# Attention steps of a pipelined attention + mixture-of-experts kernel in new positions, and one exponential as a power on GpSimd

**Trace summary.** One profiled execution on the slowest core, in us unless ns is written; L12 is line 12 of the kernel. 1 busy time (PEld: TensorE's weight loads), 2 busy tenths in 40 slices (PEclk: granted clock), 3 DMA queues, 4 the chain that ended last, 5 costly groups with the idle time before them and its releaser, 6 DMA issues. The chain is left out here.

```text
span 684.3 us, 14574 instructions
## 1 busy us (share of the span) xinstructions
PE 566.8 (83%) x3454; PEld 435.6 (64%) x3454; DVE 422.3 (62%) x1992; ACT 401.9 (59%) x1123; POOL 271.4 (40%) x334
## 2 busy tenths in 40 slices
PE   4666573999999999999899999989898999999800
PEld 2333341677777777878677787767676778888600
DVE  3889898767777767767777777666341222222156
ACT  5877664667575757667575657566353444444336
POOL 3012244054544544353545535353474322332244
PEclk9987976799999999999999999999999999999955
DMA  4543764465657666766666666666566688767588
GB/s 151 173 145 114 209 226 140 121 151 147 155 152 154 157 152 148 166 148 152 148 150 159 157 156 144 150 159 162 137 158 140 168 223 219 158 164 157 114 273 226
DMA packets 78718, 110.82 MB, mean 162 GB/s; under 512 B 9632, under 2 KB 43552, under 8 KB 78640
## 3 DMA queue, kind: packets, MB, share of 16 engines
q1 hardware_dynamic: 61152, 89.43, 44.9%
q0 software_dynamic: 17488, 20.47, 18.8%
HBM read 82.98 MB, written 26.88 MB: 161 GB/s over the span
## 5 line engine op out<-in xcount | busy, mean ns | idle before, releaser
L834 PE MATMUL bank<-arena 128*128 128x256 f32 (+1 forms) x852 | 223.3, 385 | 0.9 <-ACT arena L653 0.9
L813 PE MATMUL bank<-gu_wide,xT_buf 128*128 x568 | 177.4, 434 | 1.1 <-ACT xT_buf L648 0.6
L1339 DVE TENSOR_TENSOR arena<-arena,bank 128x256 f32<-128x256 f32 (+1 forms) x213 | 82.4, 388 | 153.8 <-ACT arena L642 152.8
L642 ACT ACTIVATE arena<-bank 128x256 f32<-128x256 f32 (+1 forms) x213 | 78.1, 367 | 157.9 <-PE bank L813 157.7
L834 PEld LDWEIGHTS bank<-arena 128*128 128x128 f32 (+1 forms) x852 | 145.7, 191 | 13.2 <-ACT arena L653 1.2
L559 POOL DMA_INDIRECT expert_sum<-y_buf,meta x71 | 112.6, 1586 | 17.7 <-issue 9.1
L813 PEld LDWEIGHTS bank<-gu_wide,xT_buf 128*128 128x128 f32 x568 | 104.0, 193 | 18.3 <-issue 1.5
L500 POOL TENSOR_TENSOR ln_std<-ln_var,half 128x2 bf16<-128x2 bf16 x48 | 40.8, 849 | 170.7 <-DVE ln_var L1063 84.1
L653 ACT ACTIVATE arena<-bank 128x128 f32<-128x128 f32 (+1 forms) x426 | 94.0, 276 | 4.6 <-PE bank L822 4.6
L536 POOL TENSOR_TENSOR pace<-half 128x1 bf16<-128x1 bf16 x87 | 18.8, 216 | 183.1 <-ACT y_buf L663 133.4
L822 PE MATMUL bank<-identf,arena 128*128 128x128 f32 (+1 forms) x426 | 81.7, 273 | 3.0 <-DVE arena L1339 3.0
(11 more groups left out here) (195 smaller groups left out, 894.7 us busy)
## 6 DMA issues: line engine op xcount, KB each, us to landing
arena<-in_down_dram SPq DMA_DIRECT2D x213, 256.0 KB, 2.9
arena<-in_gate_up_dram SPq DMA_DIRECT2D x16, 512.0 KB, 4.0
tile_rows<-dispatched SPq DMA_DIRECT2D x71, 65.0 KB
work<-in_base_dram SPq DMA_DIRECT2D x32, 128.0 KB, 2.7
out_dram<-work POOLq DMA_DIRECT2D x16, 256.0 KB, 2.6
expert_sum<-y_buf SPq DMA_DIRECT2D x16, 256.0 KB, 3.8
gu_narrow<-expert_sum SPq DMA_DIRECT2D x8, 512.0 KB, 7.2
arena<-in_gate_up_dram SPq DMA_DIRECT2D x16, 176.0 KB, 3.4
```

The lines of the kernel that those rows point to most:

```text
L642: act.activation(gated[k], ps_gu[k][:, 0:w], ACT.Silu).then_inc(s_gated, 1)
L813: last = pe.matmul(ps_gu[k][:, 0:w], x[:, n % 2, q // parts], weights.rearrange("p a n -> p (a n)"), start=(q == 0), stop=(q == CHUNKS * p ...
L834: last = pe.matmul(ps_out, hT[0:size, K % 2, q, :], down_w[0:size, K % DOWN_SLOTS, q * DIM:(q + 1) * DIM], start=(k == 0 and q == 0), stop ...
L1339: dve.tensor_tensor(gated[k], gated[k], ps_gu[k][:, w:2 * w], ALU.mult).then_inc(s_h, 1)
```

**Old kernel.**

- time, median of 3 runs: 689.91 us (689.66 to 690.48)
- the profiled execution: 686.39 us, span 684.3 us, granted clock 0.939
- TensorE (PE) busy: 566.8 us, 83%
- VectorE (DVE) busy: 422.3 us, 62%
- ScalarE (ACT) busy: 401.9 us, 59%
- GpSimd (POOL) busy: 271.4 us, 40%
- GpSimd power, 128x2 bf16 (L500): 849 ns each, x48
- GpSimd scatter to the experts (L546): 1003 ns each, x64

**Task.**

```python
def attention(base):
    q, k, v = (split_heads(relu(base @ W.T + b)) for W, b in ((Wq, bq), (Wk, bk), (Wv, bv)))
    attn = softmax(einsum('bhqd,bhkd->bhqk', q, k) * scale, axis=-1)
    return relu(merge_heads(einsum('bhqk,bhkd->bhqd', attn, v)) @ Wo.T + bo)

def experts(x):
    logits = x.reshape(-1, 256) @ router_w.T
    top_v, top_i = top_k(logits, 2)
    probs = softmax(top_v)
    g, u = einsum('th,efh->etf', x, gate_w), einsum('th,efh->etf', x, up_w)
    y = einsum('etf,ehf->eth', silu(g) * u, down_w)
    return einsum('te,eth->th', combine(top_i, probs), y)

x = x + layernorm(attention(layernorm(x)))
x = x + layernorm(experts(layernorm(x)))
```

**Modification.** The steps of the attention move to other positions of the same round. On VectorE the softmax's maxima are taken per head (position 1 and 2 in place of 2), the differences move from 3 to 2, the row sums become a step of their own at 4, ahead of the quotients that stay at 6; the output bias and its statistics move from 1 to 3, the residual from 4 to 5, and its statistics from 5 to 6, behind the quotients. The routing of a batch, which was interleaved with the norm at position 0 of the next round, moves to position 11 of the round that made the logits; places move from 3 to 1, and slots and payload ("send") from 5 to 2, no longer interleaved with other work. The input's statistics move from 10 to 9, and the second projection and the values from 9 to 10. The router's exponential of the gap is no longer ScalarE's Exp, but e to the power of the gap on GpSimd. ScalarE's softmax exponential moves from 4 to 3, and the weighting of tile 0's output to ahead of position 6's activation; GpSimd's scatter comes earlier, in two halves, with the two square roots behind them. The places' PSUM moves to another bank.

```diff
-        ps_place = bank_c[:, 0:ROW_TILES * EXPERTS]
-        ps_total = bank_c[:, 128:128 + EXPERTS]
+        ps_place = bank_b[:, 0:ROW_TILES * EXPERTS]
+        ps_total = bank_b[:, 128:128 + EXPERTS]
...
+            def gap_power(b):
+                pool.wait_ge(s_gap, b + 1)
+                pool.tensor_tensor(gap_exp[:, :], euler[:, :], gap[:, :], ALU.pow).then_inc(s_gexp, 1)
+            def dispatch(b, par, t):
...
+                if has(i, 3):
+                    gap_power(i - 3)
                 if tiles and not (isinstance(m, int) and m == 0):
                     send_back(m - 1, 2)
-                if last_round(i):
-                    dispatch(i - 3, 1 - par)
-                    send_padding()
+                if has(i, 3):
+                    dispatch(i - 3, 1 - par, 0)
                 if has(i, 2):
                     root(1, i - 2)
+                if has(i, 3):
+                    dispatch(i - 3, 1 - par, 1)
+                if last_round(i):
+                    send_padding()
                 if tiles and not (isinstance(m, int) and m == 0):
                     send_back(m - 1, 3)
                 if has(i, 2):
                     root(2, i - 2)
-                if has(i, 3) and not last_round(i):
-                    dispatch(i - 3, 1 - par)
-                if has(i, 2):
...
-                after_exp = m < GROUPS_IN_ROUNDS and (n, k) in ((1, 2), (2, 0))
+                after_exp = m < GROUPS_IN_ROUNDS and (n, k) in ((1, 1), (1, 2))
                 if after_exp:
                     hidden_in(K - 2, (k + 1) % 3)
-                early = m < GROUPS_IN_ROUNDS
-                if k == 0 and j >= 2 and not (early and n == 2):
+                if k == 0 and j >= 2:
                     weighted_out(m if n >= 2 else m - 1, (n + 2) % GROUP)
-                if early and (n, k) == (1, 2):
-                    weighted_out(m, 0)
...
-                    if p == (0 if last_round(i) else 4) and has(i, 3):
-                        act.wait_ge(s_gap, i - 2)
-                        act.activation(gap_exp[:, :], gap[:, :], ACT.Exp).then_inc(s_gexp, 1)
-                    if p == 4 and has(i, 1):
+                    if p == 3 and has(i, 1):
                         act.wait_ge(s_sub, i)
                         act.activation(probs[:, :], probs[:, :], ACT.Exp).then_inc(s_exp, 1)
-                    if p == (6 if runs_tiles(m) else 4) and has(i, 0):
+                    if p == (5 if runs_tiles(m) else 4) and has(i, 0):
...
-                    if p == 8 and has(i, 2):
+                    if p == 10 and has(i, 2):
...
-                if p == (0 if last_round(i) else 2) and has(i, 3):
+                if p == (0 if last_round(i) else 1) and has(i, 3):
                     if i == LAGS:
                         pe.wait_ge(s_const, CONSTS)
                     pe.wait_ge(s_count, i - 2)
                     if has(i, 1):
-                        wait(pe, s_s, 2 * i)
+                        wait(pe, s_s, 2 * i - 1)
...
-            def softmax_maxima(i, link):
-                dve.wait_ge(s_s, 2 * i)
-                link(dve.tensor_scalar(probs[:, :], probs[:, :], SCALE_BF16, None, ALU.mult))
-                p4 = probs[:, :].rearrange("p (u n) -> p u n", u=4)
-                link(dve.tensor_reduce(sm_max[:, :], p4, AX.X, ALU.max))
+            def softmax_maxima(i, h, link):
+                dve.wait_ge(s_s, 2 * i - 1 + h)
+                p2 = probs[:, h * 2 * SEQ:(h + 1) * 2 * SEQ]
+                link(dve.tensor_scalar(p2, p2, SCALE_BF16, None, ALU.mult))
+                link(dve.tensor_reduce(sm_max[:, 2 * h:2 * h + 2], p2.rearrange("p (u n) -> p u n", u=2), AX.X, ALU.max))
...
-            def softmax_quotients(i, link, pick):
+            def softmax_sums(i, link):
...
+            def softmax_quotients(pick):
+                p4 = probs[:, :].rearrange("p (u n) -> p u n", u=4)
                 for u in range(4):
                     ins = dve.tensor_scalar(p4[:, u, :], p4[:, u, :], sm_inv[:, u:u + 1], None, ALU.mult)
                     if u < 3:
-                        pick(6 + u)
+                        pick(5 + u)
...
+            def normed(i, link):
+                dve.wait_ge(s_root[0], i + 1)
+                dve.reciprocal(ln_inv[:, 0, :], ln_std[:, 0, :]).then_inc(c_inv, 1)
+                dve.tensor_scalar(xc[:, 0, :], x[:, 0, :], ln_mean[:, 0, 0:1], None, ALU.subtract)
+                link(dve.tensor_scalar(xc[:, 1, :], x[:, 1, :], ln_mean[:, 0, 1:2], None, ALU.subtract))
+                dve.wait_ge(c_inv, i + 1)
+                dve.tensor_scalar(xc[:, 0, :], xc[:, 0, :], ln_inv[:, 0, 0:1], None, ALU.mult)
+                dve.tensor_scalar(xc[:, 1, :], xc[:, 1, :], ln_inv[:, 0, 1:2], None, ALU.mult).then_inc(s_xn, 1)
+
+            def route(par, mark, need):
+                for t in range(ROW_TILES):
+                    ins = dve.max(highest[:, t, :], logits[:, t, :])
+                mark(ins)
+                need()
+                dve.tensor_tensor(gap[:, :], highest[:, :, 1], highest[:, :, 0], ALU.subtract).then_inc(s_gap, 1)
...
+                need()
+                mark(dve.tensor_tensor(mask[:, :, :], chosen[:, :, 0, :], chosen[:, :, 1, :], ALU.add))
+                need()
+                mark(dve.tensor_tensor(count[:, 1 - par, :], count[:, par, :], mask[:, 0, :], ALU.add))
+                need()
+                dve.tensor_tensor(count[:, 1 - par, :], count[:, 1 - par, :], mask[:, 1, :], ALU.add
+                                  ).then_inc(s_count, 1)
...
+            def send_early(i, par, mark, need):
+
+                dve.wait_ge(s_placed, i - 2)
+                mark(dve.tensor_reduce(slotf[:, :, :], picked2[:, :, :, :], AX.X, ALU.add))
+                dve.wait_ge(s_gexp, i - 2)
+                mark(dve.tensor_scalar(denom[:, :], gap_exp[:, :], 1.0, None, ALU.add))
                 need()
+                mark(dve.reciprocal(prob[:, :, 0], denom[:, :]))
+                dve.tensor_copy(slot[:, par, :], slotf[:, :, :].rearrange("p t k -> p (t k)"))
+                need()
+                mark(dve.tensor_tensor(prob[:, :, 1], prob[:, :, 0], gap_exp[:, :], ALU.mult))
+                pay = payload[:, par * 4:par * 4 + 4, :]
+                mark(dve.tensor_copy(pay[:, :, DIM // 2], dest[:, :, :].rearrange("p t k -> p (t k)")))
+                need()
+                dve.tensor_copy(pay[:, :, DIM // 2 + 1].bitcast(fp32), prob[:, :, :].rearrange("p t k -> p (t k)"))
                 dve.tensor_scalar(dest[:, :, :], dest[:, :, :], SEQ, None, ALU.add).then_inc(s_slot, 1)
...
-                    if p == 0 and (has(i, 0) or has(i, 3)):
-                        if has(i, 0):
-                            wait(dve, s_xT_ps, i)
-                            wait(dve, s_y_ps, i - 1)
-                        normed_and_route(i, other, link0, mark3, need3)
-                    if p == 1 and has(i, 2):
-                        output_bias(i, link2)
+                    if p == 0 and has(i, 0):
+                        wait(dve, s_xT_ps, i)
+                        wait(dve, s_y_ps, i - 1)
+                        normed(i, link0)
+                    if p == 1 and has(i, 1):
+                        softmax_maxima(i, 0, link5)
                     if p == 2 and has(i, 1):
-                        softmax_maxima(i, link5)
-                    if p == 3 and has(i, 1):
+                        softmax_maxima(i, 1, link5)
                         softmax_differences()
-                    if p == (0 if last_round(i) else 3) and has(i, 3):
+                    if p == (0 if last_round(i) else 1) and has(i, 3):
                         places(i, link4)
-                    if p == 4 and has(i, 2):
-                        residual_sum(i, par, pair, link2, pick)
-                    if p == 5:
-                        residual_stats_and_send(i, other, link2, mark4, need4)
-                        pick(5)
-                        if has(i, 3) and not last_round(i):
-                            sent(need4)
                     if p == 1 and last_round(i):
                         send(i, other, link4)
                         assert n4[0] == SEND_LINKS, n4
-                    if p == 6 and has(i, 1):
-                        softmax_quotients(i, link5, pick)
-                    if p == 6 and not has(i, 1):
-                        for k_ in range(6, 9):
-                            pick(k_)
...
+                    if p == 3 and has(i, 2):
+                        output_bias(i, link2)
+                    if p == 2 and has(i, 3) and not last_round(i):
+                        send_early(i, other, mark4, need4)
+                    if p == 4 and has(i, 1):
+                        softmax_sums(i, link5)
+                    if p == 5 and has(i, 2):
+                        residual_sum(i, par, pair, link2, pick)
+                    if p == 6 and has(i, 1):
+                        softmax_quotients(pick)
+                    if p == 6 and not has(i, 1):
```

(151 more changed lines are left out.)

**After the run.** Faster: a run takes 2.6% less time than it did.

The changed kernel takes 670.61 us (median of 4, 669.74 to 672.57) against 689.78 us (median of 4, 687.76 to 690.48): a ratio of 0.9735, 95% interval 0.9714 to 0.9755, 19.2 us faster. The two profiled executions stand 13.8 us apart (686.39 and 672.57 us; the one of before is faster than its median, the one of after is its slowest), so what follows accounts for their 13.6 us of span; where the other 5.6 us lie, no trace shows.

What follows compares the result with a forecast made beforehand. TensorE was taken to bound the rounds with tiles. From 689.9 us, 15 us of waits for the probabilities came off, 1 us of new waits and 2 us of prologue were added: 678 us, range 668 to 689.

Steps and rivals of the forecast that it cites:

- main mechanism: Rounds with tiles: sums go to position 4 and the weighting moves, so TensorE's wait for the probabilities shrinks; about 15 of 19.1 us back.
- TensorE bounds the rounds and loses most by waiting for the probabilities: Rounds with tiles: TensorE busy 93.6% from 200 to 300 us; transposes wait 19.1 us in 12 waits for softmax quotients.
- The sums go into idle time: VectorE: row sums, cast and reciprocal, 1.66 us before the first quotient, go to position 4, into idle time.
- The weighting no longer stands ahead of an activation: ScalarE, position 5: weighting of tile 0's output leaves the place ahead of the activation for which VectorE idles 2.19 us.
- Routing leaves the stretch ahead of the quotients: VectorE: routing and the residual's statistics leave the stretch ahead of the quotients; no separate size given.
- The small waits for tile rows stay: TensorE's small waits for tile rows, 5.0 and 3.7 us, were left as they are.
- About 1 us of new waits: Small waits for tile rows: about 1 us of new ones added.
- The prologue pays 2 us: Prologue: VectorE, busy 35.88 of 40 us, gets unfilled routing and send chains and one routing more; estimated cost 2 us.
- GpSimd's power is off the path: GpSimd, round's start: the power takes about the 849 ns of its roots, off the path.
- The other way it could go: VectorE has too little room ahead of the quotients, 694 us: Too little VectorE room between positions 1 and 6: 1.6 us a round stays, 3 to 5 us added; slower 0.14.

**Why the prediction was right, and where a term was off.**

The kernel became 19.2 us faster (689.8 to 670.6 us, ratio 0.9735). The main cause is that two waits of TensorE were removed together in the twelve rounds with expert tiles, which shrank from 375.4 to 357.3 us: the wait for the softmax probabilities (13.7 us before, none after) and the wait for the rows of the next tiles, which comes up when the first is gone. First, VectorE's row sums of the softmax moved from behind a product for which VectorE sat idle into that idle time: with the sums alone put back the changed kernel took 694.4 us. Second, GpSimd's scatter of a batch to its experts moved forward, so that the next round's tile rows can be loaded in time: with the scatter alone put back it took 688.9 us. Either one undone takes back 15.6 or 16.1 us of the rounds' 18.1 us, so both are needed. That the two moves without the others would give the whole gain is not shown.

The prediction said 678 us, 7.4 us above what was measured, in a range of 668 to 689, and faster with a chance of 0.79. Its main mechanism held; some of its terms did not. Point by point:

- *TensorE bounds the rounds and loses most by waiting for the probabilities.* Right. That wait was 13.7 us in the twelve rounds; after the change none is listed there, and TensorE is busy 98.1% from 200 to 300 us, up from 93.6%. The prediction counted 19.1 us over a stretch that began in the prologue, at 110 us; the remaining 5.4 us were a single wait at the end of the prologue, which did not go (7.7 us after). So 13.7 us came back in the rounds where it expected 15.
- *The sums go into idle time.* Right, and shown both ways: put back, they cost 23.8 us, of which 16.1 lie in the rounds; moved alone in the old kernel, the wait vanishes. VectorE took its list in order in the trace before: the exponential was finished at 260.44 us, VectorE sat idle for 2.19 us until 263.34, waiting for the input of a product, and only behind that product did the sums run. The Trainium skill ("PSUM — Partial Sum Buffer", section "Engine vs sequencer instructions") says that the queues of ScalarE, VectorE and GpSimd are strict FIFO (first in, first out); for VectorE the trace agrees with its 2.19 us.
- *The weighting no longer stands ahead of an activation.* In the old kernel by itself this gave 7 us (681.0 against 688.1 us), but in the changed kernel undoing it cost nothing (671.0 us). It and the moved sums remove the same wait; the prediction named both for one term, and their gains do not add.
- *Routing leaves the stretch ahead of the quotients.* True, but of no worth that shows: with the routing put back at position 0 the kernel took 671.8 us.
- *The small waits for tile rows stay.* This is the term that failed. They did not stay at 5.0 and 3.7 us but fell to 2.0 and 1.6 us. Had the scatter not moved, they would have grown: with the scatter put back late they were 15.0 and 1.3 us, and with the sums alone moved in the old kernel 9.9 and 4.4 us, while the load of the rows waited 20.1 us for the scatter. The prediction gave the earlier scatter no price; it acts on the next limit right behind the one that was priced.
- *About 1 us of new waits.* Measured: 4.4 us, TensorE waiting for the expert input, which VectorE now makes behind another copy.
- *The prologue pays 2 us.* Measured 4.3 us: it ends at 125.5 us in place of 121.2, with VectorE busy 102.3 us in place of 97.5. The sign was right, and the estimate was half of what was measured.
- *GpSimd's power is off the path.* Right: its 16 instructions took 1012 ns on average, and alone in the old kernel they gave no gain (690.1 against 688.1 us).
- *The other way it could go: VectorE has too little room ahead of the quotients, 694 us.* This did not come: the quotients ended 0.24 us before TensorE took them, in the round that was read. There is hardly more room than that.

Summed from the two traces: 18.1 us less in the rounds, 4.3 us more in the prologue, 0.2 us more behind; 13.6 us of span. The forecast, 12 us less, is near that in part by luck: the 5.1 us of row waits and 3.7 us of busy time that came off and were not in it make up for 3.4 us of new waits, 2.3 us of prologue and 1.3 us of the main wait by which it was too hopeful. The remaining 5.6 us of the medians' difference lie between executions that were not profiled. What the moves of the output bias, the maxima per head and the exponential are worth by themselves was not tried. The early scatter needs the places and the send, on which it waits, to come earlier too.

**What to carry to other kernels.**

On an engine that works through its list in order, look for a step whose inputs are ready while the engine idles for something else, and put it ahead of that wait: with 1.66 us of sums a round put back behind it, the kernel lost more than the whole gain. Then ask what the bounding engine will run into next once that wait is gone, here the load of the next tiles' rows behind a scatter, and move it in the same change: the sums alone gave 4.6 us of the 19.2 (682.8 against 687.3 us); the scatter alone was not tried in the old kernel. Gains of parts that shorten the same wait do not add, so a part tried alone on the old kernel and the same part undone in the new one can give 7 us and none.

**What had not been expected.**

With the sums put back alone the changed kernel was not as slow as the old one but 6.3 us slower (694.4 against 688.1 us). The prologue ended at 131.4 us, against 125.5 with the change and 121.2 in the old kernel; in it TensorE was idle 2.5 us longer than with the change, and busy 3.4 us longer at a granted clock of 0.79 in place of 0.82. Why was not examined. And two kernels in which the rows' load waits for the scatter varied widely between executions: 676.8 to 686.5 us with the sums alone moved, 687.2 to 697.3 us with the scatter late, ten executions each, against 669.7 to 672.6 us in four with the change. The old kernel with the power alone varied by 7.8 us in nine, and the old kernel itself by 5.6 us in thirteen, so the link to the scatter is not shown.

ScalarE's change from the exponential to the activation showed one table load of 1.28 us, and the activation began within 0.01 us of its end (256.83 + 1.28 to 258.12 us):

```profile
256.38 0.42 ACT L659 ACTIVATE arena<-bank 88x128 f32<-88x128 f32 x2
256.83 1.28 ACT L648 ACT_TABLE_LOAD   x1
258.12 0.38 ACT L648 ACTIVATE arena<-bank 128x256 f32<-128x256 f32 x1
```

The Trainium skill ("ScalarE activation tables: per-element evaluation and per-set limits", section "What a function is on this engine") gives 1283 ns for such a load; the trace agrees.
